# Zero rows up to 128 in the operands of both attentions, four result buffers in the rule stage, and a lighter VectorE chain in the first attention

**Profiler page.** The page is one execution under the profiler, slowest core; times in us unless marked ns, Lnnn a source line. Parts: engine busy times, 40 slices in busy tenths (PEclk is TensorE's granted clock), DMA queues, the critical chain, the costliest instruction groups (busy, mean ns, idle before and its releaser), DMA issues. The chain is left out here.

```text
span 990.9 us, 18700 instructions
## 1 busy us (share of the span) xinstructions
PE 738.9 (75%) x5758; PEld 526.0 (53%) x5763; DVE 582.3 (59%) x2325; ACT 392.4 (40%) x1914; POOL 247.9 (25%) x275
## 2 busy tenths in 40 slices
PE   4602849999488888888888888839968588999800
PEld 3201737788355555555555555526758146999800
DVE  9853326988555555555555555575668653778721
ACT  5061423555355555555555555544532011333200
POOL 7774028400100000000000000000120177707475
PEclk9955975655599999999999999968965556999955
DMA  8921631400020000000000000005000002656512
GB/s 164 89 33 47 142 71 23 97 5 0 38 113 1 2 2 1 2 1 1 2 2 1 2 2 1 2 1 86 0 0 1 5 26 73 152 131 150 124 33 52
DMA packets 103156, 41.47 MB, mean 42 GB/s; under 512 B 92488, under 2 KB 98859, under 8 KB 102443
## 3 DMA queue, kind: packets, MB, share of 16 engines
q1 hardware_dynamic: 70010, 23.74, 10.7%
q0 software_dynamic: 7168, 7.35, 5.4%
q10 hardware_dynamic: 25906, 9.47, 3.6%
HBM read 20.35 MB, written 20.19 MB: 41 GB/s over the span
## 5 line engine op out<-in xcount | busy, mean ns | idle before, releaser
L1227 PE MATMUL bank<-mask,ones_b 128*64 128x512 bf16 x832 | 228.6, 390 | 0.0
L1215 PEld LDWEIGHTS bank<-ring,wh 128*64 128x64 f32 x2048 | 140.1, 138 | 160.6 <-DVE ring L1307 160.6
L1215 PE MATMUL bank<-ring,wh 128*64 128x16 f32 x2048 | 164.9, 213 | 47.8 <-DVE ring L1307 47.8
L1062 POOL TENSOR_TENSOR an<-xc,rstd 128x128 f32 x16 | 6.3, 400 | 439.8 <-POOLq L1057 398.0
L1301 DVE TENSOR_TENSOR terms<-forget,bank 64x16 f32<-64x16 f32 x256 | 44.4, 173 | 100.5 <-ACT forget L1242 95.9
L1242 ACT ACTIVATE forget<-bank 64x16 f32<-64x16 f32 x256 | 45.5, 178 | 134.7 <-PE bank L1215 134.7
L741 ACT COPY xT<-bank 64x256 f32<-64x256 f32 x144 | 53.0, 368 | 114.1 <-PE bank L732 49.0
L1307 DVE TENSOR_TENSOR ring<-emit,tanc 64x16 f32<-64x16 f32 x256 | 42.7, 167 | 63.3 <-ACT tanc L1251 63.3
L1227 PEld LDWEIGHTS bank<-mask,ones_b 128*64 128x64 bf16 x832 | 71.0, 109 | 16.4 <-issue 6.6
L1565 POOL DMA_INDIRECT rows_in<-xc,pos_i x64 | 62.6, 978 | 68.1 <-POOLq L1520 48.9
L1304 DVE TENSOR_TENSOR_SCAN bank<-factors,terms 64x32 f32<-64x32 f32 x256 | 59.6, 233 | 15.1 <-ACT terms L1246 0.3
(11 more groups left out here) (266 smaller groups left out, 1441.4 us busy)
## 6 DMA issues: line engine op xcount, KB each, us to landing
xb<-rows_in SPq DMA_DIRECT2D x74, 128.0 KB, 2.6
rows_out<-yb ACTq DMA_DIRECT2D x48, 128.0 KB
rows_in<-place SPq DMA_DIRECT2D x2, 1792.0 KB, 8.0
rows_in<-xc ACTq DMA_DIRECT2D x3, 1024.0 KB, 6.3
rows_out<-hT SPq DMA_DIRECT2D x22, 128.0 KB, 2.7
late<-in_L_ffn_W SPq DMA_DIRECT2D x1, 2048.0 KB
span<-in_L_tok_rule_transform SPq DMA_DIRECT2D x1, 1600.0 KB, 24.1
rows_in<-xc,pos_i POOLq DMA_INDIRECT x64, 2.1
```

The costliest lines, as they stand in the source:

```text
L1215: nc.tensor.matmul(gate_sums(q, k), m.wh[:, q * C:(q + 1) * C], m.ring[:, (k - 1) % RING, :], start=False, stop=True, skip_group_check=Tru ...
L1227: nc.tensor.matmul(m.bank[2 * (w % 3)][C:P, :], m.ones_b[:, 0:C], m.mask[:, 0:512], start=True, stop=True, skip_group_check=True)
```

**Starting point.**

| stretch, us | what runs there | TensorE busy, us | VectorE busy, us | granted clock |
|---|---|---|---|---|
| 84 to 113 | scatter ends, first rule turns | 18.02 | 9.21 | 0.77 |
| 113 to 150 | rest of the rule turns, gather back | 21.18 | 11.42 | 0.80 |
| 150 to 262 | first attention | 98.90 | 89.38 | 0.56 |
| 672 to 682 | second attention, first round | 9.27 | 7.65 | 1.00 |
| 690 to 700 | second attention, in the second round | 10.00 | 6.44 | 0.59 |

**Computes.**

```python
h = base_embeddings[x];  h = einsum('bsd,bsde->bse', h, rule_transform[token_rules[x]])   # 100 rules, 64x64 each
h = h + attn0(_layernorm(h))      # layernorm with g, b; q, k, v; softmax(q k^T + rel_bias) * scale @ v;
                                  # projection with bias; layernorm with g2, b2
h = h + lstm(_layernorm(h))       # 256 steps for 16 rows, then prefix and suffix sums
h = h + attn1(_layernorm(h))      # softmax((n W) n^T / 8) @ n
h = h + experts(_layernorm(h))    # 64 experts, the best two for each token
```

**Patch.** Operands of the two attentions (`wvp`, `mqk`, `aT`, `qT`) get 128 rows. The rows above those in use are zeroed once by VectorE, ahead of routing, and the matmuls contract over all 128. The rule stage gets four result buffers, the upper halves of the `hT` tiles among them, and each store is issued six loads later and no longer four. In the first attention the mixed rows are no longer divided by the softmax sums: the variance of the undivided rows is taken with eps times the squared sum in place of eps. The product of centred rows and `g2` is read from PSUM a step later (`drain`). The third normalisation is done by ScalarE as scale and shift, and VectorE computes the shift in `refine`.

```diff
+        self.shift = sb("shift", [P, 2, 6])
...
-        self.y64 = [t[0:C, :, :].rearrange("p k (f c) -> p (k f) c", f=2) for t in self.hT]
+        self.y64 = [t[half * C:(half + 1) * C, :, :].rearrange("p k (f c) -> p (k f) c", f=2) for half in range(2) for t in self.hT]
...
-        self.mqk = [sb("mqk0", [C + 1, C + 1]), sb("mqk1", [C, C])]
-        self.wvp = sb("wvp", [C + 1, C])
+        self.mqk = [sb(f"mqk{k}", [P, C + 1]) for k in range(2)]
+        self.wvp = sb("wvp", [P, C])
...
-        self.aT = [sb(f"aT{k}", [C + 1, 2 * P]) for k in range(SLOTS)]
-        self.qT = [sb(f"qT{k}", [C + 1, 2 * P]) for k in range(SLOTS)]
+        self.aT = [sb(f"aT{k}", [P, 2 * P]) for k in range(SLOTS)]
+        self.qT = [sb(f"qT{k}", [P, 2 * P]) for k in range(SLOTS)]
...
-    y_out = [m.sem(f"rule_y{k}") for k in range(2)]
+    KEPT, LAG = 4, 6
+    y_out = [m.sem(f"rule_y{k}") for k in range(KEPT)]
...
-            for t in range(turns + DEPTH):
+            for t in range(turns + LAG):
                 if t < turns:
                     if t >= DEPTH:
                         sp.wait_ge(turned, t - DEPTH + 1)
                     sp.dma_start(m.xb[t % DEPTH][:], turn_rows(rows_in, t)).then_inc(x_in[t % DEPTH], 16)
-                if t >= DEPTH:
-                    u = t - DEPTH
+                if t >= LAG:
+                    u = t - LAG
                     sp.wait_ge(kept, u + 1)
                     rows = rows_out[u * s.TURN_ROWS:(u + 1) * s.TURN_ROWS, :]
-                    sp.dma_start(rows.rearrange("(k p) c -> p k c", p=s.RULE_ROWS), m.y64[u % 2][:]).then_inc(y_out[u % 2], 16)
-            for j in range(2):
-                sp.wait_ge(y_out[j], 16 * (turns // 2))
+                    sp.dma_start(rows.rearrange("(k p) c -> p k c", p=s.RULE_ROWS), m.y64[u % KEPT]).then_inc(y_out[u % KEPT], 16)
+            for j in range(KEPT):
+                sp.wait_ge(y_out[j], 16 * len(range(j, turns, KEPT)))
...
+            for pad in (m.wvp[C:P, :], m.mqk[0][C:P, :], m.mqk[1][C:P, :], m.mqk[1][0:C, C:C + 1]):
+                link(nc.vector.memset(pad, 0.0))
             for k in range(SLOTS):
+                link(nc.vector.memset(m.aT[k][C:P, :], 0.0))
                 nc.vector.memset(m.aT[k][C:C + 1, :], 1.0).then_inc(filled, 1)
+                link(nc.vector.memset(m.qT[k][C:P, :], 0.0))
...
-                if t >= 2:
-                    dve.wait_ge(y_out[j], 16 * (t // 2))
-                nc.vector.tensor_copy(m.y64[j][:], m.bank[2 + j][0:C, :].rearrange("p (k c) -> p k c", k=2 * TURN)).then_inc(kept, 1)
+                if t >= KEPT:
+                    dve.wait_ge(y_out[t % KEPT], 16 * (t // KEPT))
+                nc.vector.tensor_copy(m.y64[t % KEPT], m.bank[2 + j][0:C, :].rearrange("p (k c) -> p k c", k=2 * TURN)).then_inc(kept, 1)
...
-                    nc.tensor.matmul(near(n)[0:K, q_at], m.mqk[0][:], aT[0:K, :], start=True, stop=True)
+                    nc.tensor.matmul(near(n)[0:K, q_at], m.mqk[0][:], aT[:], start=True, stop=True)
...
-                        ins_ = nc.tensor.matmul(wide(n)[:, j * L:(j + 1) * L], m.qT[n % SLOTS][0:K, j * P:(j + 1) * P],
-                                                m.aT[n % SLOTS][0:K, :], start=True, stop=True)
+                        ins_ = nc.tensor.matmul(wide(n)[:, j * L:(j + 1) * L], m.qT[n % SLOTS][:, j * P:(j + 1) * P],
+                                                m.aT[n % SLOTS][:], start=True, stop=True)
...
+                if exists(n - 4):
+                    b, step = n - 4, n - 1
+                    act.wait_ge(refined, step - FIRST + 1)
+                    for j in range(HALVES):
+                        t, at = HALVES * b + j, slice(2 * HALVES + j, 2 * HALVES + j + 1)
+                        ins_ = nc.scalar.activation(m.xc[:, t, :], m.h[:, t, :], ACT.Identity, bias=m.shift[:, step % 2, at],
+                                                    scale=m.root[:, step % 2, at])
+                    ins_.then_inc(normed, 1)
...
+                nc.vector.scalar_tensor_tensor(out=m.shift[:, step % 2, :], in0=m.moment[:, step % 4, :, 0], scalar=-1.0, in1=root,
+                                               op0=ALU.mult, op1=ALU.mult).then_inc(refined, 1)
...
+            def mixed_rows(b):
+                return near(b)[:, o_at].rearrange("p (j c) -> p j c", j=HALVES)
+
             def mix(b, step):
-                st = m.stat[b % SLOTS]
+                total = m.stat[b % SLOTS][:, 4:4 + HALVES]
                 dve.wait_ge(exped, HALVES * (b + 1))
-                link(nc.vector.reciprocal(st[:, 6:8], st[:, 4:6]))
+                link(nc.vector.scalar_tensor_tensor(out=m.eps6[:, HALVES:2 * HALVES], in0=total, scalar=EPS, in1=total,
+                                                    op0=ALU.mult, op1=ALU.mult))
                 dve.wait_ge(mixed, b + 1)
-                nc.vector.tensor_tensor(m.msg[:, tiles(b), :], near(b)[:, o_at].rearrange("p (j c) -> p j c", j=HALVES),
-                                        st[:, 6:8].unsqueeze(2).to_broadcast([P, HALVES, C]), ALU.mult).then_inc(drained, 1)
-                dve.wait_ge(drained, b + 1)
-                measure(1, m.msg, b, step)
-
-            def add_back(b, step):
+                measure(1, mixed_rows(b), step)
+
+            def drain(b, step):
                 for j in range(HALVES):
                     t = HALVES * b + j
-                    ins_ = nc.vector.scalar_tensor_tensor(out=m.msg[:, t, :], in0=m.msg[:, t, :], scalar=mean_of(1, j, step - 1),
+                    ins_ = nc.vector.scalar_tensor_tensor(out=m.msg[:, t, :], in0=mixed_rows(b)[:, j, :], scalar=mean_of(1, j, step - 1),
                                                           in1=m.g2[:], op0=ALU.subtract, op1=ALU.mult)
-                link(ins_)
+                ins_.then_inc(drained, 1)
+
+            def add_back(b, step):
+                dve.wait_ge(drained, b + 1)
...
             refine(FIRST)
-            normalise(0, 0, FIRST, entered)
+            normalise(0, FIRST)
             for n in range(B + 4):
                 if exists(n - 1):
                     score(n - 1)
                 refine(n - 1)
+                if exists(n - 3):
+                    drain(n - 3, n)
                 if exists(n + 1):
-                    normalise(0, n + 1, n - 1, entered)
+                    normalise(n + 1, n - 1)
                 if exists(n - 2):
                     mix(n - 2, n)
                 if exists(n - 3):
                     add_back(n - 3, n)
-                if exists(n - 4):
-                    normalise(2, n - 4, n - 1, normed)
                 if exists(n + 2):
                     returned(dve, n + 2)
-                    measure(0, m.h, n + 2, n)
+                    measure(0, m.h[:, tiles(n + 2), :], n)
                 if n <= LAST:
...
-                    nc.tensor.matmul(narrow[k][0:C, q_at], mqk[:], m.aT[k][0:C, :], start=True, stop=True).then_inc(mQ, 1)
+                    nc.tensor.matmul(narrow[k][0:C + 1, q_at], mqk[:], m.aT[k][:], start=True, stop=True).then_inc(mQ, 1)
                 for k in slots:
                     wait_apart(pe, eQ, n(i, k))
                     for j in range(2):
-                        ins_ = nc.tensor.matmul(wide[k][:, j * 2 * P:(j + 1) * 2 * P], m.qT[k][0:C, j * P:(j + 1) * P],
-                                                m.aT[k][0:C, :], start=True, stop=True)
+                        ins_ = nc.tensor.matmul(wide[k][:, j * 2 * P:(j + 1) * 2 * P], m.qT[k][:, j * P:(j + 1) * P],
+                                                m.aT[k][:], start=True, stop=True)
...
-                    nc.vector.tensor_copy(m.qT[k][0:C, :], narrow[k][0:C, q_at]).then_inc(eQ, 1)
+                    nc.vector.tensor_copy(m.qT[k][0:C + 1, :], narrow[k][0:C + 1, q_at]).then_inc(eQ, 1)
```

**Estimate beforehand.** The prediction took TensorE at half clock to bound the first attention, with VectorE taking over at full clock. Gains of 16, 8 and about 5 us less 3 for memsets gave net 26 us: 970 us, range 957 to 989.

**Effect.** Faster: a run takes 4.0% less time than it did.

The changed kernel takes 953.46 us (median of 4 runs, 952.06 to 954.35). The kernel before, run beside it, takes 994.73 us (4 runs, 986.66 to 998.09). The ratio is 0.9595, with a 95% interval of 0.9536 to 0.9655: 41 us faster. That lies outside the predicted 957 to 989 us, on the fast side. The profiled execution took 952.06 us; its span is 950.3 us and its mean granted clock 0.861. Without the slow runs, those over 1.5% above the fastest of their kernel, that median is 992.59 us, and the gain of the rows alone is 18.5 us in place of 20.9, that of the buffers alone 12.3 in place of 9.6.

What follows compares the result with a forecast made beforehand.

Steps and rivals of the forecast that it cites:

- 16 us for the first attention: First attention: a step at full clock becomes about 5.2 us; 15 intervals averaging 6.25 us shrink by 16 us.
- That few rows, not idle time, kept the clock down: Both attentions: operands of 65 and 64 rows hold TensorE's clock down, and zero rows are enough to cure it.
- That VectorE takes over at full clock, and what its lighter chain is worth: First attention: VectorE limits at full clock; losing 0.29 and 0.54, gaining about 0.17, its step becomes about 5.2 us.
- The second attention's 8 us: Second attention: two of four rounds at half clock took about 17.2 instead of 13.2 us, so 8 us gained.
- The rule turns' 5 us: Rule stage: VectorE's copies wait for stores; 22 turns of about 1.85 us for 1.45 of TensorE return about 5 us.
- The memsets' 3 us: Ahead of routing: twelve memsets, up to 0.27 us each, in an uninterrupted VectorE stretch lose 3 us.

**Why the prediction was wrong in size and right in cause.**

The main cause of the 41 us, with 17 to 21 of them its largest single part, is TensorE's clock in the two attentions. Zero rows raise the contraction from 65 and 64 rows to 128, and the clock is then up for most of the time: 0.84 over the first attention where it was 0.56, and 1.00 over the second where it was 0.83. In the changed kernel without these rows in the matmuls, all else equal, the time went from 953.46 back to 970.32 us; with the rows alone in the kernel before, it went from 994.95 to 974.1 us. The rest is the VectorE chain of the first attention (putting the old chain back into the changed kernel cost 11.7 us) and the rule stage's buffers (alone in the kernel before, 9.6 us). Starting from 994.95 us and taking 20.9 for the rows, 9.6 for the buffers and 11.7 for the chain gives 952.8 us against 953.46 measured, so the three add up.

The forecast was 16 us for the first attention, 8 for the second and 5 for the rule turns, less 3 for memsets: 26 us, 970 us. The two traces show 20.5, 8.8 and 9.9 less 1.0, and 2.7 us behind the second attention that no term held (with 0.2 lost in the gather, the 40.6 us). So the largest misses are the rule turns, 4.9 us, and the first attention, 4.5 us.

- **That few rows, not idle time, kept the clock down: right.** In the kernel before, TensorE was busy 50.64 of 51 us at a granted clock of 0.50. With the light VectorE chain but 65 rows it was busy 36.41 of 37 us at 0.52; with 128 rows, 24.06 of 31 us at 1.00. The Trainium skill, page "TensorE: Matmul & The Clock Gate", section "Part 1: The HAM clock gate (the "warmup" mystery)", says that the gate follows how busy TensorE has recently been, with 1.2 GHz when idle and 2.4 GHz when busy. The two levels agree with these traces, as the scores of a step take 1.91 or 1.03 us; that busy time decides does not, by the busy time of the profile, since the busier stretch had the lower clock.
- **That VectorE takes over at full clock, and what its lighter chain is worth: right, a little low.** With the rows alone the step was 5.82 us, as the short fast stretch of the kernel before had promised; with the lighter chain it was 5.00 us, where the forecast said 5.2 (VectorE's old work less the two operations that leave it, plus one that comes). The 15 intervals from the first step to the last shrank by 17.6 us (94.4 to 76.8 us), not 16, although some steps still ran at half clock (0.87 in the stretch from 151 to 186 us). Another 2.9 us, which the sum did not have, came from the rest of the stage, most of it the draining steps after the last start (22.2 to 19.3 us).
- **The second attention's 8 us: right.** The whole of it, 61.08 to 52.35 us, is 8.7 us: all four rounds last about 13.05 us where two had lasted 17.2.
- **The rule turns' 5 us: the step that failed.** VectorE's copies waited for stores, as the forecast said; the size it gave that wait was wrong. The forecast had the right two numbers, 1.85 us a turn for 1.45 us of TensorE, and then credited 5 us for 22 turns, when their difference alone makes 22 times 0.40, or 8.8 us. No row supported the discount. From the third turn on TensorE then ran a turn every 1.44 us without a gap, and the stage shrank from 47.85 to 38.00 us, 8.3 us in the turns and 1.5 between the last product and the next stage; with the buffers alone in the kernel before it took 37.8 us, and the kernel 9.6 us less. With four buffers but the old place of the stores, the stage took 40.8 us, so about 7 us were the copies' wait for stores; the other 3, by one trace of each, go with the place of the stores in SyncE's queue ahead of the next load, on which TensorE still waited 3.0 us.
- **The memsets' 3 us: too high.** VectorE reached the routing 3.75 us later, yet the first rule transposes began at 94.1 us on average in the four traced kernels with the memsets (93.96 to 94.25) and at 92.2 us in the three without (91.72 to 93.03): 1.9 us. The rest lay beneath GpSimd's gathers of the embeddings: in the kernels without the memsets GpSimd went on from these to its first scatter, at 47.8 to 49.2 us, with no wait beyond the 0.30 us that lie between all of them; with the memsets it stood still for 1.4 to 2.7 us and began at 50.2 to 50.5 us.
- **What no term held.** Behind the second attention the changed kernel's trace is 2.7 us shorter, in code that the change does not touch. The two traces agree up to the warming matmuls of the experts (98.49 and 98.50 us behind the second attention); 1.2 us then lie in the experts' turns and 1.2 in GpSimd's last gathers. Between the traces of the five experiments, which run the same code there, the whole stretch varies from 256.8 to 258.1 us, against 258.6 before and 255.9 after. So it is best taken for scatter that happened to favour the changed kernel; no run isolates it.

Taken together: a forecast of 970 us would have been about 965 with the rule turns at their own difference of 8.8 us and the memsets at 1.9; the rest is spread over the shorter step, the drain, the end of the rule stage, the second attention and the 2.7 us behind the second attention.

**What to carry to other kernels.**

Where TensorE is busy nearly all the time at half clock, look at how many rows its matmuls contract; zero rows up to 128 cost no matmul time here and gave back most of the full clock. Few rows alone are no proof, as matmuls of 65 rows between others of 128 ran at full clock in this kernel's experts (below). Look next for the engine that takes over at full clock, because its chain sets what the clock is worth: here VectorE, 5.82 us a step, and 5.00 after it was lightened. Where a stage's turn is longer than its busiest engine's work for that turn and the gap is a wait for a buffer, credit the whole gap unless some row shows the next limit.

**What the runs showed of the hardware.**

- A matmul that contracts 128 rows is no slower than one that contracts 65: the scores of one step of the first attention (four records) took 1.91 us at half clock and 1.03 at full clock with either number of rows. So the rows cost time only in their memsets. The first two lines are the changed kernel's, with 128 rows; the other two are those of the changed kernel with its matmuls over 65 rows:

```profile
149.78 1.91 PE L900 MATMUL bank<-aT,qT 128*128 128x256 f32 x4
...
158.68 1.03 PE L900 MATMUL bank<-aT,qT 128*128 128x256 f32 x4
...
196.09 1.03 PE L900 MATMUL bank<-aT,qT 65*128 65x256 f32 x4
...
207.46 1.91 PE L900 MATMUL bank<-aT,qT 65*128 65x256 f32 x4
```

- The clock with few rows is not steady from run to run. The same second attention with 64 rows took 61.1, 61.1, 56.6 and 53.3 us in the traces of four kernels, and the kernel before scattered from 986.73 to 1005.32 us over 19 runs. With the rows every traced second attention took about 52.4 us, and the changed kernel's four runs lie within 2.3 us. That the spread has the same cause as the speed is likely from this, but no run isolates it.
- With few rows the clock also rises by itself at times: 14 us at 1.00 amid the half-clock steps of the run with the rows in use only. After it the clock fell although TensorE had been busy 11.50 of those 14 us; in the changed kernel, with 128 rows, it held at 24.06 of 31 us.
- With 128 rows the clock is not always full either: with the zero rows alone it was 0.86 from 190 to 240 us, TensorE busy 37.29 of 50 us. No run shows what sets it there.
- Matmuls of 65 rows do not bring the clock down wherever they stand: from 860 to 940 us of the kernel before, the experts' turns mix projections over 65 rows with transposes and products over 128, and the granted clock is 1.00 with TensorE busy 77.08 of 80 us. The first attention before mixed them as well, at 0.50, so what in the mixture decides is open.
